# Experts' layer and cluster layer as one stage: the two weights multiplied together on chip, then one product over the tokens

## What was changed

One stage, `stage_moe`, takes the place of `stage_experts` and `stage_clusters`. With F the cluster layer's weight, it computes F·W on chip (`compose`, 8 x 2 x 24 matmuls of 512 columns), the experts' matrices folded into F (two groups of 24) and into the centroids, and the centroids times W (192 matmuls of 64 columns). The tokens are then multiplied once by F·W: for each of 4 token groups and 8 output blocks, 24 matmuls and 3 of the folded experts. `z` is neither stored nor loaded. The routing product has 200 columns instead of 136, the last 64 being centroids times W. The host lays the second weight, the experts' matrices and the centroids out so that no transposes of weights remain; W is used as it lies. The split tokens are kept for two groups only, in the place of F. Loops over output blocks are written out instead of `Fori`. The copies of the adapter blocks by GpSimd are the same.

```diff
-def stage_experts(nc, g):
+def stage_moe(nc, g):
...
+        wh = at("wh", [P, KC, D], A, F32R); wl = at("wl", [P, KC, D], A + 32 * K, F32R); wr = at("wr", [P, KC, D], A + 32 * K)
+        fh = at("fh", [P, KC, D], B, F32R); fl = at("fl", [P, KC, D], B + 32 * K, F32R); fr = at("fr", [P, KC, D], B + 32 * K)
+        xh = [at(f"xh{s}", [P, KC, TB], B + 32 * K * s, F32R) for s in range(2)]
+        xl = [at(f"xl{s}", [P, KC, TB], B + 32 * K * s + 16 * K, F32R) for s in range(2)]
+        x = [at(f"x{s}", [P, KC, TB], C + 16 * K * s) for s in range(2)]
...
+            def load_x(i):
+                n = i % NTB
+                sp.dma_start(x[i % 2][:, :, :], g["dram"]["x1"][:, :, n * TB:(n + 1) * TB].rearrange("k p t -> p k t")).then_inc(x_in[i % 2], 16)
+
+            def load_f(i):
+                sp.dma_start(fr[:, 2 * i:2 * i + 2, :], g["ffnT"][:, 2 * i:2 * i + 2, :]).then_inc(f_in[i], 16)
+
+            sp.dma_start(cr[:, :, :], g["centT"]).then_inc(c_in, 16)
+            for i in range(4):
+                sp.dma_start(wr[:, 2 * i:2 * i + 2, :], g["moe_W"][2 * P * i:2 * P * i + 2 * P, :].rearrange("(k p) d -> p k d", p=P)).then_inc(w_in[i], 16)
+            sp.dma_start(hcT[:, :, 0:HL], g["moeT"]).then_inc(hc_in, 16)
+            load_x(0)
             by_half = g["itok_lang"].rearrange("(t h) -> h t", h=2)
             for h in range(2):
+                sp.dma_start(lang_i[h * SEQ:(h + 1) * SEQ, :], by_half[h, :].partition_broadcast(SEQ), allow_slow_non_contiguous=True).then_inc(small_in, 16)
+            sp.dma_start(asg_i[:, :], g["assign"].rearrange("(c p) -> p c", p=P), allow_slow_non_contiguous=True).then_inc(small_in, 16)
+            sp.dma_start(bias[:, :], g["ffn_b"].rearrange("(c p) -> p c", p=P), allow_slow_non_contiguous=True).then_inc(small_in, 16)
+            load_x(1)
+            load_f(0)
+            load_f(1)
+            sp.wait_ge(hl_full, BT)
+            load_x(2)
+            load_f(2)
+            load_f(3)
+            sp.wait_ge(hl_full, 2 * BT)
+            load_x(3)
+            sp.dma_start(br[:, :, :], g["moeBT"]).then_inc(b_in, 16)
+            sp.wait_ge(hl_full, 3 * BT)
+            load_x(4)
+            sp.wait_ge(selected, 1)
+            sp.wait_ge(row_full, 2)
+            load_x(5)
+            for i in range(UNITS):
+                n, o = i // KC, i % KC
+                sp.wait_ge(added, i + 1)
+                sp.dma_start(g["dram"]["x2"][o, :, n * TB:(n + 1) * TB], x[n % 2][:, o, :]).then_inc(x2_st, 16)
+                if o == KC - 1 and n < 2:
+                    sp.wait_ge(x2_st, 16 * (i + 1))
+                    load_x(n + 6)
+            sp.wait_ge(x2_st, 16 * UNITS)
...
+            def high_f(i):
+                act.wait_ge(f_in[i // 2], 16)
+                copy(fh[:, i, :], fr[:, i, :]).then_inc(hi, 1)
+
             for n in range(NTB):
+                for t in range(BT * n, BT * n + BT):
+                    act.wait_ge(hl_full, t + 1)
+                    copy(hl[:, t, :], aux_ps[:, t % 4, 0:HC]).then_inc(hl_out, 1)
+                for i in ((0, 1), (2, 3), (4, 5, 6, 7), ())[n]:
+                    high_f(i)
+            act.wait_ge(b_in, 16)
+            copy(bh[:, :, :], br[:, :, :]).then_inc(hi, 1)
...
+            def high_g(d):
+                act.wait_ge(g_full, d + 1)
+                for i in range(2):
+                    copy(wh[:, 4 * i:4 * i + 4, d * P:(d + 1) * P], out_ps[:, (2 * d + i) % 4, :].rearrange("p (a b) -> p a b", b=P)).then_inc(g_hi, 1)
+
+            high_g(0)
...
+            def high_x(n):
+                act.wait_ge(x_in[n % 2], 16 * (n // 2 + 3))
+                for k in range(KC):
+                    if n >= 2 and k == 0:
+                        act.wait_ge(out_full, KC * (n - 1))
+                    copy(xh[n % 2][:, k, :], x[n % 2][:, k, :]).then_inc(xh_done, 1)
+
+            high_x(0)
+            high_x(1)
+            high_x(2)
+            high_x(3)
...
+            low(cl[:, :, :], cr[:, :, :], ch[:, :, :], 1)
+            for i in range(KC):
+                low(wl[:, i, :], wr[:, i, :], wh[:, i, :], i + 2)
+            dve.wait_ge(small_in, 64)
             link(v.tensor_copy(lang[:, :], lang_i[:, :]))
+            link(v.tensor_copy(asg[:, :], asg_i[:, :]))
+            for i in range(KC):
+                low(fl[:, i, :], fr[:, i, :], fh[:, i, :], KC + 2 + i)
+            low(bl[:, :, :], br[:, :, :], bh[:, :, :], 2 * KC + 2)
+            dve.wait_ge(hl_out, TILES)
...
+            for i in range(2):
+                dve.wait_ge(fb_hi, i + 1)
+                s = slice(TB * i, TB * i + TB)
+                tt(fbl[:, s], out_ps[:, i, :], fbh[:, s].bitcast(F32), ALU.subtract).then_inc(fb_lo, 1)
+            dve.wait_ge(fb_hi, 3)
+            tt(cbl[:, :], out_ps[:, 2, 0:CLUST], cbh[:, :].bitcast(F32), ALU.subtract).then_inc(fb_lo, 1)
+
+            def low_g(d):
+                for i in range(2):
+                    dve.wait_ge(g_hi, 2 * d + i + 1)
+                    w = slice(d * P, (d + 1) * P)
+                    tt(wl[:, 4 * i:4 * i + 4, w], out_ps[:, (2 * d + i) % 4, :].rearrange("p (a b) -> p a b", b=P),
+                       wh[:, 4 * i:4 * i + 4, w].bitcast(F32), ALU.subtract).then_inc(g_lo, 1)
+
+            low_g(0)
...
+            low_x(0)
+            dve.wait_ge(row_out, 2)
+            for i in range(UNITS):
+                n, o = i // KC, i % KC
+                dve.wait_ge(out_full, i + 1)
+                stt(dense[:, i % 2, :], out_ps[:, i % 4, :], bias[:, o:o + 1], tok_row[:, n * TB:(n + 1) * TB], ALU.add,
+                    ALU.mult).then_inc(freed, 1)
+                dve.wait_ge(freed, i + 1)
+                if i == 1:
+                    low_x(1)
+                r = x[n % 2][:, o, :]
+                stt(r, dense[:, i % 2, :], row_sel[:, o:o + 1], r, ALU.mult, ALU.add).then_inc(added, 1)
+                if o == 3 and n in (1, 2):
+                    low_x(n + 1)
...
         @block.tensor
         def _(pe):
             ident = cst(g, "ident")
+            mm = nc.tensor.matmul
+
+            def product(out, wh, wl, rh, rl, start, stop, **kw):
+                mm(out, wh, rh, start=start, stop=False, **kw)
+                mm(out, wh, rl, start=False, stop=False, **kw)
+                return mm(out, wl, rh, start=False, stop=stop, **kw)
+
+            for i in range(KC):
+                pe.wait_ge(lo, i + 2)
+                for d in range(KC):
+                    w = slice(d * P, (d + 1) * P)
+                    m = product(out_ps[:, 0, CLUST * d:CLUST * d + CLUST], wh[:, i, w], wl[:, i, w], ch[:, i, :], cl[:, i, :],
+                                i + d == 0, i == KC - 1 and d == KC - 1)
+            m.then_inc(cw_full, 1)
+            pe.wait_ge(cw_out, 1)
             for n in range(NTB):
+                pe.wait_ge(x_in[n % 2], 16 * (n // 2 + 1))
+                for t in range(BT * n, BT * n + BT):
+                    if t >= 4:
+                        pe.wait_ge(hl_out, t - 3)
+                    c = slice((t % BT) * P, (t % BT) * P + P)
+                    for k in range(KC):
+                        m = mm(aux_ps[:, t % 4, 0:HC], x[n % 2][:, k, c], hcT[:, k, :], start=k == 0, stop=k == KC - 1)
+                    m.then_inc(hl_full, 1)
+            pe.wait_ge(lo, 2 * KC + 2)
+            for i in range(2):
+                s = slice(TB * i, TB * i + TB)
+                for k in range(KC):
+                    m = product(out_ps[:, i, :], bh[:, k, :], bl[:, k, :], fh[:, k, s], fl[:, k, s], k == 0, k == KC - 1)
+                m.then_inc(fb_full, 1)
+            for k in range(KC):
+                m = product(out_ps[:, 2, 0:CLUST], bh[:, k, :], bl[:, k, :], ch[:, k, :], cl[:, k, :], k == 0, k == KC - 1)
+            m.then_inc(fb_full, 1)
+
+            def compose(d):
+                w = slice(d * P, (d + 1) * P)
+                for i in range(2):
+                    if d == 0:
+                        pe.wait_ge(fb_lo, i + 1)
+                    elif d == 1:
+                        pe.wait_ge(fb_lo, 3)
+                    if d >= 2:
+                        pe.wait_ge(g_lo, 2 * (d - 2) + i + 1)
+                    s = slice(TB * i, TB * i + TB)
+                    for k in range(KC):
+                        m = product(out_ps[:, (2 * d + i) % 4, :], wh[:, k, w], wl[:, k, w], fh[:, k, s], fl[:, k, s], k == 0, k == KC - 1)
+                m.then_inc(g_full, 1)
+
+            compose(0)
+            pe.wait_ge(gated, 1)
             for n in range(NTB):
+                for t in range(BT * n, BT * n + BT):
+                    m = nc.tensor.transpose(aux_ps[:, n, (t % BT) * P:(t % BT) * P + P], hl[:, t, 0:ER], ident)
+                m.then_inc(hwT_full, 1)
+            compose(1)
+            pe.wait_ge(hwT_lo, NTB)
+            for t in range(TILES):
+                c = slice(t * P, (t + 1) * P)
+                m = product(aux_ps[:, t // 8, (t % 8) * CLUST:(t % 8 + 1) * CLUST], hwTh[:, c], hwTl[:, c], cbh[:, :], cbl[:, :],
```

(176 more changed lines are left out.)

434 lines of the change are left out of this document (55 added, 379 removed), and 3 rows, old and new, of the table NAMES.

## What the kernel has to compute

```python
def moe(x, language_ids, W, Wr, A, B):                 # L0_cond2
    base = einsum('btd,od->bto', x, W)
    logits = einsum('btd,ed->bte', x, Wr) + 5.0 * one_hot(language_ids)[:, None, :]
    topw, topi = top_k(logits, 2)
    gates = sum(one_hot(topi, 8) * softmax(topw)[..., None], axis=-2)
    h = einsum('btd,erd->bter', x, A)
    return base + 2.0 * einsum('bter,bte,eor->bto', h, gates, B)

def clusters(input, weight, bias, centroids, assignments):  # L0_ffn
    x = input.reshape(-1, 1024)
    dots = softmax(x @ centroids.T / 0.1, axis=-1)
    hits = dots > 0.01
    query_sel, cluster_sel = any(hits, axis=1), any(hits, axis=0)
    row_sel = cluster_sel[assignments]
    dense = x @ weight.T + bias
    return where(query_sel[:, None] & row_sel[None, :], dense, 0)

x2 = x1 + clusters(moe(x1, ...), ...)
```

## Where the time went without the edit

| | |
|---|---|
| time, median of 3 runs (lowest, highest) | 3804.26 us (3801.92, 3806.06) |
| profiled execution: time, span | 3806.03 us, 3804.5 us |
| granted TensorE clock, mean | 0.967 of full speed |
| PE busy (share, instructions) | 3613.6 us (95%, 18686) |
| PEld (weight loads) busy | 2999.2 us (79%) |
| DVE (VectorE) busy | 1901.3 us (50%) |
| ACT (ScalarE) busy | 873.9 us (23%) |
| POOL (GpSimd) busy | 610.3 us (16%) |
| DMA | 325.89 MB, mean 86 GB/s |
| first TensorE instruction of the experts' stage | 917.60 us from the span's start |
| last product of the cluster stage | 1437.0 us |
| first TensorE instruction of the SwiGLU stage | 1452.3 us |

### Its profile

The page is one execution under the profiler, slowest core; times in us unless marked ns, Lnnn a source line. Parts: engine busy times, 40 slices in busy tenths (PEclk is TensorE's granted clock), DMA queues, the critical chain, the costliest instruction groups (busy, mean ns, idle before and its releaser), DMA issues. The chain is left out here.

```text
span 3804.5 us, 49720 instructions
## 1 busy us (share of the span) xinstructions
PE 3613.6 (95%) x18686; PEld 2999.2 (79%) x18686; DVE 1901.3 (50%) x2878; ACT 873.9 (23%) x1268; POOL 610.3 (16%) x468
## 2 busy tenths in 40 slices
PE   6999999996998997999999999999999968999999
PEld 5777777775775686888888878888888856889999
DVE  5656666662312424555555565555555568333222
ACT  3333333332101103222222133222222222330000
POOL 1111111112400003111111143111111236000000
PEclk9999999997998998999999989999999979999999
DMA  3011000104712325222222253222222241343332
GB/s 135 25 34 34 28 29 27 34 28 151 256 63 102 127 95 151 72 74 66 72 72 66 67 166 103 62 70 77 62 70 77 62 164 53 98 141 122 107 108 75
DMA packets 257375, 325.89 MB, mean 86 GB/s; under 512 B 78652, under 2 KB 193468, under 8 KB 252164
## 3 DMA queue, kind: packets, MB, share of 16 engines
q1 hardware_dynamic: 253156, 301.00, 25.6%
q0 software_dynamic: 4128, 23.60, 1.9%
HBM read 282.30 MB, written 65.83 MB: 92 GB/s over the span
## 5 line engine op out<-in xcount | busy, mean ns | idle before, releaser
L1556 DVE TENSOR_TENSOR swiglu_y_acc<-swiglu_y_acc,swiglu_d_ps 128x512 f32<-128x512 f32 x704 | 478.6, 686 | 572.1 <-PE swiglu_d_ps L1663 548.7
L1661 PE MATMUL swiglu_gu_ps<-swiglu_xh,swiglu_wts 128*128 128x512 f32 (+1 forms) x1504 | 571.9, 382 | 23.9 <-DVE swiglu_xl L1538 23.6
L1663 PE MATMUL swiglu_gu_ps<-swiglu_xh,swiglu_wts 128*128 128x512 f32 (+1 forms) x1504 | 565.8, 378 | 0.0
L1662 PE MATMUL swiglu_gu_ps<-swiglu_xl,swiglu_wts 128*128 128x512 f32 (+1 forms) x1504 | 565.6, 378 | 0.0
L1328 POOL TENSOR_TENSOR swiglu_wts<-swiglu_raws,swiglu_wts 32x1024 fp32r<-32x1024 f32 x88 | 216.5, 2460 | 1079.1 <-ACT swiglu_wts L1402 1079.1
L1661 PEld LDWEIGHTS swiglu_gu_ps<-swiglu_xh,swiglu_wts 128*128 128x128 f32 (+1 forms) x1504 | 279.3, 186 | 76.8 <-POOL swiglu_wts L1334 15.3
L1663 PEld LDWEIGHTS swiglu_gu_ps<-swiglu_xh,swiglu_wts 128*128 128x128 f32 (+1 forms) x1504 | 279.5, 186 | 57.5
L1662 PEld LDWEIGHTS swiglu_gu_ps<-swiglu_xl,swiglu_wts 128*128 128x128 f32 (+1 forms) x1504 | 279.9, 186 | 50.7 <-issue 0.2
L1661 PE MATMUL swiglu_d_ps<-swiglu_ph,swiglu_wts 128*128 128x512 f32 x672 | 270.3, 402 | 7.1 <-DVE swiglu_y_acc L1556 7.1
L1663 PE MATMUL swiglu_d_ps<-swiglu_ph,swiglu_wts 128*128 128x512 f32 x672 | 263.1, 391 | 0.0
L1662 PE MATMUL swiglu_d_ps<-swiglu_pl,swiglu_wts 128*128 128x512 f32 x672 | 262.1, 390 | 0.0
(11 more groups left out here) (359 smaller groups left out, 6984.9 us busy)
## 6 DMA issues: line engine op xcount, KB each, us to landing
swiglu_raws<-in_WguT SPq DMA_DIRECT2D x86, 512.0 KB, 3.5
swiglu_raws<-own_lora_b SPq DMA_DIRECT2D x264, 128.0 KB, 3.6
conv_toep<-krev SPq DMA_DIRECT2D x32, 1024.0 KB, 5.5
swiglu_raws<-in_WdT SPq DMA_DIRECT2D x44, 512.0 KB, 3.5
own_lora_b<-in_lora POOLq DMA_DIRECT2D x32, 352.0 KB, 3.8
attn_probT<-in_x SPq DMA_DIRECT2D x16, 512.0 KB, 3.2
attn_prob<-in_x SPq DMA_DIRECT2D x16, 512.0 KB, 3.3
own_x<-attn_ao SPq DMA_DIRECT2D x16, 512.0 KB, 3.2
```

What stands on the lines that cost most here:

```text
L1556: tt(y, y, d_ps[:, bank, :], ALU.add).then_inc(added, 1)
L1661: mm(out, wh, rh, start=start, stop=False)
L1662: mm(out, wh, rl, start=False, stop=False)
L1663: return mm(out, wl, rh, start=False, stop=stop)
```

## A guess before measuring

TensorE was taken to bound both layers, with transfers close only at the head. Removals of 167 us less costs of 64 to 72 us gave a net of about 102 us, so 3702 us, range 3665 to 3740.

## Measured

New time over old: 0.9743, so faster.

The changed kernel takes 3704.99 us, the median of 4 runs (3702.73 to 3707.51), against 3803.09 us of the kernel before in the same comparison (3799.3 to 3806.06, 4 runs). The ratio is 0.9743, with a 95% interval of 0.9726 to 0.976: faster by 98 us.

A forecast was written before the change was run, and what follows sets the result against it.

The forecast's parts named there:

- opposite case: Head of the kernel: loads get only a fifth of the DMA rate, head stretches 110 us or more, 3815 us; slower 0.02.
- 240 products at 0.23 us are 55 us: Both layers: products of 512 tokens fall from 1536 to 1296, taking 55 us off the path.
- Four-byte products, 50 us: 32 expert products and 32 of the centroids go, about 25 us each by estimate, since records overlap in part.
- The marks of tokens and clusters: Row of token marks in the reduced type: gives 3 us.
- Transposes, 34 us: Of 160 transposes at 0.24 us apiece, all but 16 go, giving 34 us.
- Second layer's start, 25 us: Second layer's start, with loads, idle time and a granted clock of 0.86 over 80 us, goes: about 25 us.
- Narrow products, 20 us by estimate: 192 narrow products of weight and centroids are put on the path, costing 20 us by estimate.
- Waits for transfers of 20 to 25 us beside the copies: Before folding: 18 MB must arrive against 23.6 MB of copies, 111 us where TensorE needs about 85; 20 to 25 us waits.
- the loads get half of the DMA rate: Head, beside the adapter copies: loads run at half of 324 GB/s, so 18 MB take 111 us.
- First product over the tokens, 4 us: The one start over the tokens costs some 4 us, since split tokens overwrite the second weight's place.
- Narrow folded products, 9 us: New stage: narrow folded products and dots add 9 us.
- Routing products, 14 us: 128 routing products get 200 columns instead of 136, adding 14 us.

## Afterwards

### Why the prediction was right on the time, and where its terms were off

The prediction was 3702 us, with a range of 3665 to 3740 us; measured are 3705.0 us. The time is right, but several terms were mis-sized or missing, and that they cancel to within 3 us is in part luck. On one side, the product of the centroids and W cost 21 us more than forecast, the waits for transfers 1 to 6 us and the routing products 5 us, and the transposes gave 10 us less. On the other side, the first start gave 16 us and small waits in the old experts' stage some 10 us, which the sum did not have, and the four-byte products gave 12 us more, the products of 512 columns 4 us.

The prediction's own sum has a slip. The costs that it lists (20, 14, 9, 20 to 25 and 4 us) add up to 67 to 72 us, not 64 to 72, so its terms give a net of 95 to 100 us and a time of 3704 to 3709 us, where it says 102 and 3702. The size of its opposite case is off too: 18 MB at a fifth of 324 GB/s take 278 us, 167 us more than at half, and not 110.

**What made the kernel faster.** The main cause is that TensorE, which sets this stretch, has less to do. On the side of removals its timeline lost 68 us of products of 512 columns (1536 became 1296), 53 us of four-byte products, 24 us of transposes and 6 us for the marks, 151 us; new work takes 70 us of it back, and idle time fell by 23 us. That is 104 us between attention and SwiGLU in the profiled executions (564.1 to 460.4 us), whose spans differ by 102 us; the medians of the kernel's time differ by 98 us. That such work counts nearly in full was tested on the kernel before: with 252 products of the cluster layer left out it took 3750.5 us instead of 3803.4 us, 0.21 us per product where their starts are 0.23 us apart; with the four-byte products cut from 512 to 16 columns the stretch became 42.5 us shorter, and TensorE's timeline had lost 41.8 us of them (the kernel itself took 33 us less, 3770.5 us, for attention ended 5 us later in that profile and the part behind the stretch took 2.7 us longer, for a reason that the profile does not show). The transposes and the second layer's start were not taken out by themselves; their shares come from the timelines alone.

**240 products at 0.23 us are 55 us: right, 59 us.** The count is as forecast. By the distance of starts the products of 512 columns gave 68 us, but 9 us of that are work of four-byte products: 22 times the product right behind one takes 0.63 us instead of 0.23, at full clock, while the four-byte product's second record seems to take 0.03 us.

**Four-byte products, 50 us: too little, 62 us.** They filled 52.9 us by their own starts (21.4 for the experts, 31.5 for the centroids), and the 9 us above are theirs as well. The marks of tokens and clusters gave 6 us, where 3 were forecast.

**Transposes, 34 us: too much, 24 us.** The price of 0.24 us was read from the first transposes after 28 us of idle time, at a granted clock of 0.50, where their starts are 0.21 us apart. In the middle of the stage, at full clock, the starts are 0.11 us apart; the 72 transposes of W and the experts' matrices took 8.5 us in all, the 64 of the second weight 8.0 us. A price read at a low clock was multiplied over a stretch that runs at full clock. The 160 counted are those of 128 columns, and they gave 20.5 us; 32 smaller ones, which were not in the count, gave 3.5 us.

**Second layer's start, 25 us: right.** Its loads and splits had left TensorE idle for 10.0 and 7.6 us and in some small pieces, about 23 us in all, and these are gone.

**Narrow products, 20 us by estimate: this step failed, they took 41 us.** These are the 192 matmuls of 64 columns that multiply the centroids by W. At full clock the folded centroid products of the same width have starts 0.10 to 0.11 us apart, which would make 20 us for 192. All 192 ran at a granted clock of 0.50 and 0.213 us apart, although TensorE was busy for 41.2 of 42 us. Two starts of them in the kernel after, 0.21 us apart:

```profile
904.68 0.40 PE L887 MATMUL moe_out_ps<-moe_cl,moe_wh 128*128 128x64 f32 x1
904.89 0.40 PE L888 MATMUL moe_out_ps<-moe_ch,moe_wl 128*128 128x64 f32 x1
```

With GpSimd's copies of adapter blocks held back they stayed at 0.50 as well. With the copies held back and the same product turned round, so that W streams through in 512 columns, the clock was full after 5.2 us and the block took 16 us. The Trainium skill, page "TensorE: Matmul & The Clock Gate", section "What's actually happening", says that "the default state is throttled, and activity releases the throttle". This case agrees for the wide form; for the back-to-back matmuls of 64 columns it does not, as the clock stayed at 0.50 for all of their 41 us.

**But that doubled cost was not on the path.** With 168 of the 192 left out, the kernel took 3707.9 us, no less than the full 3705.0 us. The waits for tokens grew from 23.4 to 63.9 us instead. So a cost of 20 us, as in the estimate, which lies between the 5 and the 41 us of the two runs, would not have made the kernel faster either. It was wrong to add the price of the narrow products to the waits: at the head the later of two finishes, TensorE's work or the transfers, counts, and not the sum. Once the adapter copies were held back, the narrow shape did cost: turning the product round then took 15 us off the stretch (427.4 to 412.3 us; 19.7 us in the kernel's time, of which the rest lies outside the stretch).

**Waits for transfers of 20 to 25 us beside the copies: right within a microsecond or so.** They are 26.0 us, 23.4 us for tokens and 2.6 us for the experts' matrices, at a DMA share of 0.99 and 389 GB/s. With the copies of 23.6 MB held back until the routing products were done, the waits for tokens vanished and the kernel took 3675.5 us, 29.5 us less. The sizes behind it were both too small: from the issue of the first load (893.5 us) to the first folding product (1021.9 us) 128 us passed, where 111 were forecast, and TensorE had 94 us of work there, not 85. That the loads get half of the DMA rate was only a rough rule. The queue was also held by four small strided loads of 4 KB each, whose issue took 13.6 (two of them), 5.1 and 14.2 us ahead of the second token group, as the timeline of the issuing queue in the kernel after shows:

```profile
903.32 13.61 SPq L670 DMA_DIRECT2D moe_lang_i<-in_itok_lang  x2
916.98 5.12 SPq L671 DMA_DIRECT2D moe_asg_i<-in_assign  x1
922.14 14.16 SPq L672 DMA_DIRECT2D moe_bias<-in_ffn_b  x1
936.34 14.77 SPq L658 DMA_DIRECT2D moe_x<-own_x  x1
```

Moving them behind the tokens and weights cut the wait for tokens from 23.4 to 11.9 us and let the folding begin 14.7 us sooner, and brought 19.4 us of waiting for VectorE's work behind the gates in its place, with 3707.5 us in all. The Trainium skill, page "DMA: Bandwidth & Descriptors", section "Rules for kernel authors", states that a strided last dimension becomes one descriptor per element; the trace agrees: the four loads hold 4096 elements, and from 903 to 951 us the trace has 4838 packets under 512 B, most of them of 4 bytes, with the DMA rate at 0 to 111 GB/s between 916 and 926 us (40 slices of 1.2 us):

```profile
GB/s 420 420 351 320 372 387 497 325 379 429 445 111 28 29 0 60 78 110 226 234 247 190 192 234 186 204 232 157 262 318 371 404 342 362 371 292 362 180 288 351
DMA packets 7953, 12.92 MB, mean 269 GB/s; under 512 B 4838, under 2 KB 5862, under 8 KB 7371
```

The issue is not always this long. In the kernel before, the same two loads of the language numbers follow two small loads only (0.5 MB and 32 KB), and were issued in 1.4 us:

```profile
894.43 1.41 SPq L647 DMA_DIRECT2D experts_lang_i<-in_itok_lang  x2
```

**Not in the prediction: the first start.** Before, TensorE sat idle for 28.3 us until these small strided language loads had landed, which its first transposes waited for. Now it begins after 12.1 us, for W and the centroids are all it needs. In the sum these 16 us stand against the 21 us that the narrow products cost more than forecast, in a stretch where transfers set the end anyway.

**First product over the tokens, 4 us: it was 1.9 us. Narrow folded products, 9 us: 9.5 us. Routing products, 14 us: they took 19 us more.** The granted clock was 0.83 in their stretch, where TensorE waited for tokens three times. With the copies held back and no such wait they took 45.8 us instead of 52.8 us, which is 12 us more than before the change.

### What to carry to other kernels

Where TensorE is the limit, multiply weights together once when there are more tokens than columns of the weight (1296 against 1536 products here), and price the saving by the distance of starts, taken in a stretch whose granted clock is the one that the saved work ran at. At the head of a stage do not add TensorE's work and the waits for transfers: work out when each is done, and take the later; here 36 us of work could go without a gain, and holding back background copies gave 29.5 us. Give TensorE the long side of a product to stream (the block took 16 us instead of 42 here), and put small strided loads neither ahead of the large ones nor so late that the next step waits for them.

### What the runs showed of the hardware

- 192 matmuls of 64 columns, each with its weight load, kept TensorE 98% busy for 42 us by the records, and the granted clock stayed at 0.50 (1.2 GHz) throughout, with the copies beside the loads and with the copies held back. 48 matmuls of 512 columns after the same idle time had it at full (2.4 GHz) from 5.2 us on.
- A four-byte product of 512 columns in the experts' layer took 0.86 us of TensorE's time at full clock (two records of 0.43 us). Where a product of the reduced type followed, the second record seemed to last 0.03 us and the follower 0.63 us instead of 0.23, so the distance of starts put 0.4 us of each in the wrong row.
- Loads of 4 KB with strided elements held their issuing queue for 14.2 us in the changed kernel (the longest of four), and for 9.5 us with the copies held back. Two of them at the start of the stage before were issued in 1.4 us.
- The DMA engines moved 389 GB/s at a share of 0.99 from 943 to 1020 us. The eight loads of tokens in the stage, 2 MB each, landed after 21.2 us in the median, where loads of 0.5 MB in the SwiGLU stage landed after 3.6 us.
